# GpSimd scales state 7 instead of state 30 in a selective scan over 32 states

### What is the reference?

```python
dt = softplus(einsum('blr,dr->bld', dt, dt_proj_w) + dt_proj_b)
A = -exp(A_log)
def step(h, inputs):
    dt_t, x_t, B_t, C_t = inputs
    h = h * exp(dt_t[..., None] * A) + (dt_t * x_t)[..., None] * B_t[:, None, :]
    y = einsum('bds,bs->bd', h, C_t)
    return h, y
```

### What was edited?

In each chunk POOL makes the transposed input of state 7 (issued at its state 4) and no longer that of state 30 (issued at its state 27). State 30 is now one of DVE's own: PE broadcasts B for it, and DVE multiplies between the two scans of state 29. DVE no longer multiplies for state 7, and PE flips that state's input back. The number of states of each engine stays 15, 5 and 12.

```diff
 ACT_U = [2, 5, 8, 9, 12, 13, 16, 17, 18, 21, 24, 25, 28, 29, 31]
-POOL_U = [3, 11, 15, 20, 30]
+POOL_U = [3, 7, 11, 15, 20]
 FLIP_U = sorted(ACT_U + POOL_U)
 DVE_U = [s for s in range(S) if s not in FLIP_U]
```

### What does the profiler show before the change?

How to read it: one execution, slowest core, us unless ns; L and a number is a source line. 1 busy time by engine, 2 the same in 40 slices (tenths; PEclk the granted TensorE clock), 3 DMA queues, 4 the chain that set the end, 5 groups by cost and what they waited for, 6 DMA issues and landing times. The chain is left out here.

```text
span 1748.9 us, 26285 instructions; the slowest of 8 cores (1740.5 to 1748.9 us)
## 1 busy us (share of the span) xinstructions
PE 1421.2 (81%) x8576; PEld 1046.2 (60%) x8576; DVE 1537.6 (88%) x1387; ACT 1462.4 (84%) x2789; POOL 1479.9 (85%) x902
## 2 busy tenths in 40 slices
PE   2797878888787878868797888999888989867686
PEld 1466666666565656647676656666665756656432
DVE  7498999999999999969998999999999999999311
ACT  4699998898988888959888998999999898978250
POOL 0099999999999999889999989999999999999300
PEclk9898989999999999989898999999999999999688
DMA  4444332333323333653335332423223333333501
GB/s 116 106 115 105 94 102 85 98 98 93 97 88 105 91 97 99 107 90 100 93 93 132 106 106 90 115 91 103 83 96 104 91 101 93 100 91 107 128 19 66
DMA packets 134404, 170.25 MB, mean 97 GB/s; under 512 B 48246, under 2 KB 64892, under 8 KB 134268
## 3 DMA queue, kind: packets, MB, share of 16 engines
q1 hardware_dynamic: 133244, 167.12, 34.6%
q10 hardware_dynamic: 1024, 1.44, 0.3%
HBM read 148.85 MB, written 14.94 MB: 94 GB/s over the span
## 5 line engine op out<-in xcount | busy, mean ns | idle before, releaser
L887 POOL TENSOR_TENSOR hc<-h,c_sb 128x1024 f32<-128x1024 f32 x512 | 1209.9, 2376 | 51.7 <-issue 26.5
L1818 DVE TENSOR_TENSOR_SCAN h<-decay,carry,u_ps 128x512 f32<-128x512 f32 x896 | 1075.0, 1259 | 50.9 <-PE u_ps L1485 34.3
L1131 ACT ACTIVATE decay<-dt,a_neg 128x512 f32<-128x512 f32 x1024 | 671.3, 711 | 30.0 <-DVE h L1818 23.9
L1485 PE MATMUL y_ps<-ident,hc 128*128 128x128 f32 x4096 | 551.3, 279 | 18.2 <-POOL hc L887 18.2
L1485 PEld LDWEIGHTS y_ps<-ident,hc 128*128 128x128 f32 x4096 | 486.1, 145 | 41.5 <-POOL hc L887 22.3
L1485 PE MATMUL u_ps<-ident,u_t 128*128 128x128 f32 x2560 | 380.5, 287 | 106.7 <-DVE h L1818 71.1
L1485 PEld LDWEIGHTS u_ps<-ident,u_t 128*128 128x128 f32 x2560 | 307.6, 148 | 227.2 <-DVE h L1818 94.7
L1119 ACT ACTIVATE u_t<-dtx_t,b_t 128x256 f32<-128x256 f32 x960 | 406.7, 495 | 11.6 <-PE u_ps L1485 10.7
L1801 DVE TENSOR_TENSOR u_ps<-dtx,u_ps 128x1024 f32<-128x1024 f32 x192 | 232.5, 1211 | 11.4 <-PE u_ps L1672 10.1
L867 POOL TENSOR_TENSOR u_t<-dtx_t,b_t 128x1024 f32<-128x1024 f32 x80 | 152.6, 1907 | 80.9 <-ACTq L1106 80.9
L1818 DVE TENSOR_TENSOR_SCAN h<-decay,u_ps 128x512 f32<-128x512 f32 x128 | 146.1, 1198 | 10.5 <-PE u_ps L1485 7.7
(11 more groups left out here) (217 smaller groups left out, 1244.9 us busy)
## 6 DMA issues: line engine op xcount, KB each, us to landing
c_sb<-bc_dram SPq DMA_DIRECT2D x512, 256.0 KB, 3.2
x_dram<-x SPq DMA_DIRECT2D x16, 256.0 KB, 3.9
padded<-x SPq DMA_DIRECT2D x12, 256.0 KB, 5.1
edge<-padded SPq DMA_DIRECT2D x96, 32.0 KB
x_dram<-decay SPq DMA_DIRECT2D x4, 512.0 KB, 4.2
bc_dram<-cen SPq DMA_DIRECT2D x16, 128.0 KB, 3.8
x_dram<-z SPq DMA_DIRECT2D x4, 512.0 KB, 4.8
z<-x_dram SPq DMA_DIRECT2D x4, 512.0 KB, 7.2
```

The costliest lines, as they stand in the source:

```text
L887: pool.tensor_tensor(hc[:, at % HC_RING], h[:, at % H_RING], c_sb[:, at % C_RING:at % C_RING + 1, :].broadcast_to([P, NH, T]), ALU.mult).t ...
L1131: act.activation(decay[:, index(b, c, s) % DECAY_RING, half], dt[:, c % 2, half], ACT.Exp, scale=a_neg[:, at:at + 1]).then_inc(a_made, 1)
L1485: return pe.matmul(dst, src, ident[:, :], is_transpose=True, skip_group_check=True, **flags)
L1818: dve.tensor_tensor_scan(h[:, at % H_RING, place], decay[:, at % DECAY_RING, place], u_ps[:, u_slot(at, place)], start, ALU.mult, ALU.add) ...
```

### How long did it take before?

| | |
|---|---|
| time, median of 3 | 1751.05 us (1750.44 to 1751.85) |
| profiled execution | span 1748.9 us on the slowest core, all cores 1740.5 to 1748.9 us |
| granted TensorE clock, die 0 / die 1 | 0.946 / 0.947 |
| busy share | PE 81%, DVE 88%, ACT 84%, POOL 85% |
| 500 to 600 us | PE 82.6%, DVE 96.9%, ACT 88.9%, POOL 95.6% busy |
| 1100 to 1200 us | PE 91.5%, DVE 96.4%, ACT 92.2%, POOL 97.2% busy |

### Faster or slower?

The kernel now needs 0.82% more time.

The changed kernel took 1767.60 us (median of 5 runs, 1763.93 to 1773.46) beside 1751.85 us for the kernel before. The ratio is 1.0082, with a 95% interval of 1.0062 to 1.0103: 0.82% of 1751.85 us, about 14 us, slower.

What follows compares the result with a forecast made beforehand. Vector scans set the pace, GpSimd close behind. Per chunk 1.6 us more at state 30 less 1.1 saved at state 7, plus a few tenths: 0.6 in 15 chunks, 9 us, less 2, gives 7 more: 1758 us, range 1742 to 1769.

Steps and rivals of the forecast that it cites:

- The late term: Ahead of state 30's first scan: multiplication and second scan of state 29 now follow TensorE's late work, 1.6 us more per chunk.
- The early term: At state 7: the Vector engine no longer multiplies there, saving some 1.1 us per chunk.
- a few tenths for TensorE at states 8 to 10: Around states 8 to 10: a third flip in a row beside the projections may add a few tenths of a us.
- The other side: GpSimd's late u_t ends most flipped-input waits (42.0 us); without it about 1 us per chunk goes, 1737 us; faster: 0.27.

### Why was the prediction right in its direction and its range, and which step failed?

The forecast was 1758 us (1742 to 1769), 7 us more than before. Measured were 1767.6 us, 0.82% or 14 us more. Direction and range held; the size came out at about twice the forecast, and one term of the sum failed.

**What sets the result, stated outright.** The move puts a multiplication of 1.2 us on the Vector engine at state 30, where it counts, and takes one away at state 7, where little of the saving reaches the end of the chunk: the waits that follow take it back. With state 30 moved to the Vector engine alone (the late half), the kernel took 1770.5 us, ratio 1.0087; with state 7 then moved to GpSimd as well (the change), the ratio was 1.0082. The first move costs all of the loss; the second, which should have paid for most of it, gives back 0.05%, less than the intervals can tell from nothing. The halves do not add up in the other order: with state 7 moved to GpSimd alone (the early half), the ratio was 1.0104, and moving state 30 as well brought it to 1.0082, where it takes 1.9 us per chunk off GpSimd as well, and the waits at states 11, 12 and 22 fell by 4.6 us and the longer maxima told of below by 13.3. What both orders show is that the early half saves next to nothing or costs. Read straight across, from before to after, 15 chunk lengths (means of the eight cores in the profiled executions) grew by 13.4 us, from 1449.4 to 1462.8: the waits at states 11, 12 and 22 by 8.7 us, those at 30 and 31 by 4.4, and the Vector engine's work by 1.0; the other waits fell by 0.7.

**The late term (1.6 us more per chunk) held in kind and was a little too large.** The broadcast for state 30 does stand in the flip's place behind the copy and the variance matmul, and behind it come a multiplication and the second scan of state 29. From TensorE's start to the first scan of state 30 the forecast was 2.9 us; the trace has 2.8. With the late half alone, the 15 chunk lengths grew from 1449.4 to 1467.4 us, 1.2 us per chunk: 1.6 us in each of the eight of the first image (784.1 to 796.8), 0.8 in the seven of the second (665.3 to 670.6). What was missing is that chunks of the second image had waited up to 1.0 us more for the decay of state 31; that wait went in exchange. In most of them the waits at 30 and 31 were 1.3 + 1.0 us and became 2.1 to 2.4 us in one piece.

**The early term (1.1 us saved per chunk at state 7) is the step that failed.** Of it, 0.3 us per chunk came through: the length fell from 1467.4 us with both states on the Vector engine to 1462.8 with 7 on GpSimd, 4.6 us over 15 stretches. The Vector engine's work fell by 13.3 us (1393.2 to 1379.9; net of 4.1 us for the longer maximum told of below), but the waits at states 11, 12 and 22 rose by 9.3 us (9.4 to 18.7). The Vector engine got to these states sooner, and their inputs did not. All that came through is in the first image (796.8 to 792.0 us); in the second nothing did (670.6 and 670.7). There the way can be followed, in means over its chunks, counted from the first scan of state 6. With 7 on GpSimd the Vector engine starts state 8 at 4.7 us in place of 5.8, 1.1 us sooner; state 12 at 16.1 in place of 16.7; state 22 at 45.8 in place of 45.9. GpSimd, over 95% busy before, is handed 1.9 us more just ahead of it, and its input for state 20 is ready at 35.5 us where it was at 35.6: no sooner, though everything on the Vector engine ahead of it is. TensorE waits for that input, and the broadcast of state 22 stands behind it in TensorE's queue (43.0 us, 43.1 before this move). TensorE's waits for GpSimd's inputs, on the slowest core, were 15.0 us with 7 on the Vector engine and 27.9 us in the changed kernel (20.8 and 35.0 us with state 30 on GpSimd); what rose are those at states 11 and 15 (by 4.1 and 4.2 us, means of the cores), while the one at 20 was there already (11.2 and 11.6 us). The prediction had itself said that GpSimd was close behind, and then took the saving at its full size. It had a few tenths for TensorE at states 8 to 10; the waits came at 11, 12 and 22.

That the forecast's range held is in part luck: the late term was too large by 0.4 us per chunk (6 us of the sum), the early one by 0.8 (12 us), and the two errors pull against each other.

**Not foreseen: two engines meeting in SBUF.** The first maximum of the dilation (the 3x3 maximum of the next image, made in chunks 2 to 5 of the first) reads two SBUF tensors. It took 0.80 us before, 0.79 with the late half alone, and 1.80 in the changed kernel: 4 us in four chunks. Before, a GpSimd instruction ended 0.24 us after the maximum began; now it ends 1.20 us after, and in both the maximum ends 0.56 us later. With both states on GpSimd it took up to 7.3 us, the dilation's work rose from 21.2 to 38.6 us, and the kernel took 1771.4 us, ratio 1.0104, with less arithmetic on the Vector engine. The Trainium skill, page "SBUF — State Buffer", section "Who interferes with whom", says that a Vector instruction with two SBUF inputs contends with a GpSimd instruction that reads SBUF, and that whichever comes first makes the other wait. The traces agree in this: a small copy of GpSimd that came up while the maximum was in took 0.62 to 0.65 us, and 0.20 elsewhere. The page has the second wait until the first finishes; here a maximum that began at 503.75 us outlasted several instructions of GpSimd and ended 0.55 us after the row of them had, and the measurement decides. Leaving that maximum out of the changed kernel (a memset in its place) gave 1765.3 us, 2.3 us less by the medians and 7 us by the ratios (1.0043 for 1.0082, with intervals that overlap), but its four chunks were only 0.6 us shorter in all, and the next maximum then took 2.85 us for 1.98. So what the meeting costs the changed kernel in the end is not settled; with both states on GpSimd these four chunks took 410.2 us for 395.5.

**Not foreseen: the clock.** After the multiplication of state 30 the Vector engine runs four scans in a row, and TensorE, which has caught up, then idles 2.1 us ahead of the broadcast of state 1, 1.7 us before. In 84 of 128 chunks (12 before; 73 with the late half alone, 13 with the early half alone) the granted clock then fell from full speed (2.4 GHz) to half (1.2 GHz) for some 4 us. In the dearest case the chunk took 99.1 us in place of 95.1; in the others, the means of the cores with and without the stretch lay 2.1 us apart or less. Four extra broadcasts in that idle time took all of these stretches away and brought the chunks of the second image back to their length of before (665.3 us for seven, from 670.7), while those of the first got 1.7 us longer, and the time fell only from 1767.6 to 1764.8 us. In the kernel before, the same filling gave a ratio of 0.9991. So of the time this is a part of about 3 us, and not the main cause. It comes with the late half, whose price above includes it.

**The other side.** The forecast named as the strongest way to a gain that GpSimd's late input for state 30 ends the waits there, with 1737 us. It is refuted: with that input off GpSimd, the waits at 30 and 31 rose from 28.0 to 32.9 us, since ScalarE's copy and the variance matmul ahead in TensorE's queue set them. TensorE had waited for that input of GpSimd by only 3.0 us in all before (mean of the cores).

What stays open: why the Vector engine waits more at state 12 was not tried by itself. And the start of the 15 lengths came 2.9 us later (191.8 us for 188.9), 2.5 us with the early half alone and 1.1 with the late half alone; with state 7 on GpSimd the first chunk has a wait of 2.2 us for a decay at state 8 that the others lack, but no run removes it.

### What carries over to other kernels?

Moving equal work between two engines does not cancel out over a loop body: each end counts by the wait that comes next after it. A saving is worth something only if no wait for another engine that is itself no sooner ready follows before the end of the body; a cost behind the last such wait counted in full or nearly so here. When several engines are over 90% busy, run each half of a swap by itself, and look at what the receiving engine delivers next. Before giving GpSimd work in a stretch, look for Vector instructions there that read two SBUF tensors: here one was held up for as long as 6.7 us while GpSimd worked without a pause.

### What did the runs show of the hardware?

- A Vector maximum of 128 x 516 f32 with both inputs in SBUF took 0.80 us where a GpSimd instruction ended 0.24 us after it had begun, 1.76 us where one ended 1.20 us after, and 7.28 us against a row of them that ended 6.73 us after: in each it ended 0.55 or 0.56 us behind GpSimd. In the long case the maximum did not get its turn at the instruction boundaries inside the row; in the changed kernel it did, with as unbroken a row behind. What decides between the two is not shown. A memset of the same size in the same place took 0.49 us.
- An idle time of TensorE of 2.13 us on one core (the row at 1176.66 us above) was followed by some 4 us at half the granted clock, while one of 2.13 us at the same place of the same chunk on another core was not:

```profile
1160.66 0.39 PE L1672 MATMUL u_ps<-b_parts,select 96*128 96x512 bf16 x1 [2.13 <-DVE h L1818]
```

  In that chunk the three cores that had the stretch took 98.0 to 99.6 us, the five others 95.0 to 96.2. The number of chunks with one differed from core to core, 7 to 12 of 16; the spans of the cores of this kernel lay 20 us apart (1751.4 to 1771.5), those of the kernel before 8 us.
